# Beginning the second attention's first batch with only its own row maxima done, and putting the second batch's queries and row maxima between the units of the attention

## The chip, the cores and the metric

The kernel runs on one core of a Trainium2 chip. The metric is the device time of one execution in microseconds (us). Five engines each take their own list of instructions in order and are tied together by semaphores: TensorE (PE, matmuls; PEld is its weight loads), VectorE (DVE), ScalarE (ACT), GpSimd (POOL) and SyncE (SP, which issues DMAs). Matmul results land in eight PSUM banks, `ps[:, 0]` to `ps[:, 7]`, of 128 partitions by 512 floats.

## The reference

A two-layer network on `x` (2 batches, 512 tokens, 128 channels) with a context of 2 x 154 rows of 96 channels. Each layer is a gated cross attention and a gated mixture of experts:

```
x = x + tanh(g_xattn[0]) * attention0(ctx, layernorm(x), mask)     # 2 heads of 64, keys: 154 context rows + 512 latents
x = x + tanh(g_ffn[0])   * experts0(layernorm(x))                  # 8 experts, the best 2 of each token, SiLU
x = x + tanh(g_xattn[1]) * attention1(layernorm(x), ctx)           # 16 heads of 8, keys: 154 context rows
x = x + tanh(g_ffn[1])   * experts1(layernorm(x))                  # 12 experts, the best 2, and one shared expert, GELU
```

attention1, which the change is about, is

```
q = (x @ wq + bq); k = (y @ wk + bk); v = (y @ wv + bv)            # each split into 16 heads of 8
attn = softmax(q @ k.T / sqrt(8));  out = (attn @ v) @ wo + bo
```

The softmax subtracts each row's maximum, so the scores are made twice: once by rows of queries to find the maxima, and once transposed, with the maximum already inside the query operand, for the exponential.

## The kernel before

The 1024 tokens are eight tiles of 128, four for each batch (`T = 8`, `TB = 4`). The order of every engine is written out by hand. The stages follow each other: first attention, routing and sorting of tokens to experts, first experts ("first feed-forward"), second attention, routing, second experts.

**A feed-forward's start.** For each batch the tokens are normalised (`variance`, `scale_tokens` on DVE), transposed (`turn_tokens`/`turn_attended` on PE, copied by ACT), multiplied by the router's weights (`route`), DVE chooses two experts a token (`logits`, `choose`), PE counts ranks (`ranks`), DVE makes the slots (`slots`). POOL then writes the token rows to their slots by eight indirect DMAs a batch (`send`, L510), SP loads tiles of sorted tokens back, and PE transposes the first of them (`turn_tile`). While it waits PE runs matmuls whose results nobody reads (`idle`, L759), 12 of them (24 instructions: an fp32 matmul is two) before the first feed-forward and 14 before the second.

**Before the second attention.** DVE adds the experts' results of batch 0 (`combine(0, 0)`), normalises batch 0, does the same for batch 1, and then stages the queries of batch 0 and of batch 1 (L1615 to L1622). PE turns and projects both batches (L754, L1065). Then, for each of the eight tiles, PE turns the queries (`turn_queries` into bank 6), ACT copies them (`q1_turned`), PE makes the row scores (`row_scores1`: four matmuls of 512 columns, L405, into banks 0 to 3, and four of 128, L410, into bank 4 or 5), DVE takes three maxima (L1635 twice, L1640), writes them with the opposite sign into the staged queries (`shifts`, L1628, L1629), PE turns the full queries (bank 7), and ACT copies them (`q1_full`).

**The second attention** (`attend`, 40 units, 20 for each batch). A unit is one score matmul (L1101), one exponential on ACT (L591) and one value matmul (L1111, two instructions). Banks 0 to 3 are a ring of four scores, so PE is two scores ahead. Before, unit 0 waits for all eight tiles' queries and maxima, and three `idle` go ahead of it. Three tasks stand between the units, by the numbers of `PROJECT1, TURN1, ROUTE1 = 26, 33, 37`: the output projection, turning and routing of batch 0. Batch 1's follow after the last unit, among the shared expert's units.

**Powers and roots.** The reciprocal root of the variance is made either by ACT (`root`, then a reciprocal on DVE) or by POOL (`power`, L439). The first attention is `attend` too, with 22 units and a ring of two; its tasks are placed by `PROJECT0, TURN0, ROUTE0`.

## Time and profile before

| | |
|---|---|
| three runs | 398.53, 400.04, 400.11 us; median 400.04 |
| the profiled execution | 399.62 us, of it 397.7 from first to last instruction |
| mean granted TensorE clock | 0.919 of full speed |
| busy | PE 341.6 us, DVE 223.9, ACT 161.9, POOL 124.3 |
| share of the chain that ended last | PE 66%, DVE 22%, DMA 5%, issue 3% |

The chain that ended last is the chain of work followed back from the last instruction. In it PE's own work leads from 103.99 to 182 (first feed-forward), DVE's maxima from 210.43 to 231.84, PE's units from 236.48 to 278.87, and PE again from 324.29 to 382. Times below are us from the span's start; the granted clock is 1.00 at 2.4 GHz and 0.50 at 1.2 GHz. A busy PE isn't always a working one: the pauses that count are those where its row names a releaser in brackets.

### The profile page before, as it was taken

What the parts mean: (1) busy time and instruction counts of PE and PEld (TensorE: products, weight loads), DVE (VectorE), ACT (ScalarE), POOL (GpSimd) and SP (SyncE); (2) the same over time, 40 slices, a digit from 0 to 9 for tenths busy, and PEclk for the clock granted to TensorE, in tenths of its full rate; (3) what the DMA queues carried; (4) which work ended last, traced back from release to release, by engine and by line L of the source; (5) the groups of instructions that cost most, each with busy time, mean ns of one, the idle gap of its engine ahead of it and who ended that gap; (6) DMA issues with size and microseconds to landing.
All of it is one profiled execution on the core that took longest, in us unless ns stands there. A gap on an engine that the chain in (4) does not pass through costs nothing.

```text
span 397.7 us, 6427 instructions
## 1 busy us (share of the span) xinstructions
PE 341.6 (86%) x1900; PEld 261.0 (66%) x1900; DVE 223.9 (56%) x743; ACT 161.9 (41%) x389; POOL 124.3 (31%) x152
## 2 busy tenths in 40 slices
PE   6768999997699999999579879999857899999950
PEld 2546566566259999996367645555546459999940
DVE  7675743675715555451879941365867326666634
ACT  4372534432014554448143335556311026666620
POOL 7164700156593333332000000000072713444430
PEclk9895999998899999999759999999977899999985
DMA  7992000001136999962900000000010127999905
GB/s 230 338 296 65 2 1 2 0 8 51 35 84 220 329 306 322 313 228 64 356 18 2 0 2 0 0 0 2 0 36 22 51 70 262 372 375 346 334 15 154
DMA packets 31937, 52.79 MB, mean 133 GB/s; under 512 B 4026, under 2 KB 23968, under 8 KB 31904
## 3 DMA queue, kind: packets, MB, share of 16 engines
q1 hardware_dynamic: 29280, 48.05, 37.5%
q0 software_dynamic: 2624, 4.34, 3.1%
q8 instruction: 16, 0.26, 0.3%
q14 instruction: 17, 0.14, 0.1%
HBM read 44.04 MB, written 9.51 MB: 135 GB/s over the span
## 4 chain that ended last, share of the span: by engine, by line
PE 66%; DVE 22%; DMA 5%; issue 3%; ACT 2%; POOL 1%; SPq 0%; POOLq 0%; DVEq 0%
PE ps L787 19%; PE ps L800 10%; PE ps L759 9%; PE ps L1111 8%; PE ps L754 5%; DVE mx L1635 4%; PE ps L1014 3%; DVE xres L1234 2%; PE ps L1101 2%; DMA qkv<-ys 2%; DMA wgt<-in_W 2%; PE ps L1005 2%; PE ps L922 1%; PE ps L1006 1%; DVE mx L1545 1%
## 5 line engine op out<-in xcount | busy, mean ns | idle before, releaser
L787 PE MATMUL ps<-xT,wgt 128*128 128x128 f32 x692 | 105.5, 276 | 1.1 <-ACT xT L559 0.5
L787 PEld LDWEIGHTS ps<-xT,wgt 128*128 128x128 f32 x692 | 90.9, 192 | 2.5 <-issue 1.9
L520 POOL DMA_INDIRECT ys<-probs,ids x50 | 49.0, 980 | 81.3 <-DVE probs L1282 42.1
L800 PE MATMUL ps<-wgt,qkv 128*128 128x128 f32 x346 | 67.2, 276 | 0.4 <-DVE qkv L1261 0.2
L759 PE MATMUL ps<-ident 128*128 128x512 f32 (+2 forms) x120 | 51.9, 590 | 5.2 <-DVE ckv L1581 3.5
L800 PEld LDWEIGHTS ps<-wgt,qkv 128*128 128x128 f32 x346 | 52.5, 192 | 0.9 <-DVE qkv L1261 0.4
L591 ACT ACTIVATE probs<-ps 128x512 f32<-128x512 f32 x54 | 31.9, 597 | 38.0 <-PE ps L1006 22.4
L1261 DVE TENSOR_TENSOR qkv<-ps,probs 128x128 f32<-128x128 f32 x92 | 26.8, 292 | 33.4 <-ACT probs L580 33.4
L510 POOL DMA_INDIRECT xs<-zx,pos x32 | 31.3, 977 | 41.6 <-DVE pos L1420 32.5
L1263 DVE SCALAR_TENSOR_TENSOR qkv<-ps,wgt,probs 128x128 f32<-128x128 f32 x81 | 28.4, 350 | 26.4 <-ACT probs L580 23.1
L759 PEld LDWEIGHTS ps<-ident 128*128 128x128 f32 x120 | 25.5, 221 | 26.9 <-issue 19.9
L580 ACT ACTIVATE probs<-ps 128x128 f32<-128x128 f32 x92 | 25.5, 278 | 32.1 <-PE ps L787 30.8
L580 ACT ACTIVATE probs<-ps,wgt 128x128 f32<-128x128 f32 x81 | 29.8, 368 | 21.4 <-PE ps L787 16.2
L439 POOL TENSOR_TENSOR rstd<-rstd,half 128x4 f32<-128x4 f32 x3 | 3.1, 1032 | 107.4 <-DVE rstd L1154 107.3
L1111 PE MATMUL ps<-probs,v_a 128*128 128x512 f32 x64 | 32.6, 594 | 0.2 <-ACT probs L591 0.2
L559 ACT ACTIVATE xT<-ps 128x128 f32<-128x128 f32 x50 | 13.9, 277 | 42.5 <-PE ps L754 41.3
L1204 DVE RECIPROCAL rcp<-ps 64x512 f32<-64x512 f32 x4 | 13.4, 3359 | 20.8 <-PE ps L1111 20.8
L1101 PE MATMUL ps<-q_s,k_a 128*128 128x512 f32 x32 | 23.6, 748 | 0.0
L559 ACT ACTIVATE q_s<-ps 128x512 fp32r<-128x512 f32 (+1 forms) x20 | 11.9, 596 | 27.4 <-PE ps L754 27.4
L1545 DVE TENSOR_REDUCE mx<-ps 128x1 f32<-128x666 f32 x16 | 13.5, 850 | 15.1 <-PE ps L959 15.0
L1014 PE MATMUL ps<-probs,v_a 128*128 128x512 f32 x40 | 21.3, 617 | 0.0
L1635 DVE TENSOR_REDUCE mx<-ps 128x8 f32<-128x1024 f32 x16 | 19.4, 1216 | 1.8 <-PE ps L405 1.8
(248 smaller groups left out, 525.5 us busy)
## 6 DMA issues: line engine op xcount, KB each, us to landing
wgt<-in_W SPq DMA_DIRECT2D x23, 768.0 KB, 5.0
wgt<-in_W SPq DMA_DIRECT2D x27, 643.0 KB, 5.4
xg<-xs SPq DMA_DIRECT2D x50, 68.0 KB, 4.4
qkv<-ys SPq DMA_DIRECT2D x8, 256.0 KB, 3.8
xs<-fill SPq DMA_DIRECT2D x1, 1836.0 KB, 21.4
xs<-fill SPq DMA_DIRECT2D x1, 1564.0 KB, 15.4
ys<-probs,ids POOLq DMA_INDIRECT x50, 5.0
xres<-in_x SPq DMA_DIRECT2D x2, 256.0 KB, 3.4
```

The costliest lines, as they stand in the source:

```text
L510: pool.indirect_dma_start(xs[layer][:, :], bass.IndirectOffsetOnAxis(ap=pos[:, c, t:t + 1], axis=0), zx[:, c, t, :], None).then_inc(q["sen ...
L520: pool.indirect_dma_start(ys[layer][:, :], bass.IndirectOffsetOnAxis(ap=ids[:, g % RY:g % RY + 1], axis=0), yrow(g), None, bounds_check=2 ...
L580: act.activation(gact[:, s % 4, 0:n], ps[:, s % 4, 0:n], L.function, bias=bias)\
L591: act.activation(probs[:, u % 4, :], ps[:, u % ring, :], ACT.Exp, bias=bias_of(u))\
L759: pe.matmul(ps[:, bank, 0:blocks * P].rearrange("p (a k) -> p a k", a=blocks), ident[:, :], ident[:, :].unsqueeze(1).broadcast_to([P, bloc ...
L787: last = pe.matmul(ps[:, s % 4, k * SW:k * SW + L.width_of(job)], w[:, (k * blocks + j) * P:(k * blocks + j + 1) * P], tokens, start=True, ...
L800: last = pe.matmul(ps[:, 4 + job % 2, h * P:(h + 1) * P], hid[:, s % 4, h * P:(h + 1) * P], w, start=(j == 0 and h == 0), stop=(j == block ...
L1014: return pe.matmul(ps[:, 4 + 2 * b + h, :], v_a0[:, 5 * b + block, h, :], p, start=(block == 0 and (b, h) != (1, 1)), stop=(block == 4 and ...
L1101: return pe.matmul(bank, k, q_s1[:, g, b * COLS:(b + 1) * COLS], start=True, stop=True)
L1111: return pe.matmul(ps[:, 4 + 2 * b + a, :], v, p, start=(c == 0 and j == 0), stop=(c == 1 and j == 4))
L1263: ins = dve.scalar_tensor_tensor(out=hid[:, s % 4, 0:n], in0=value, scalar=bias_of(job, blocks + j, blocks), in1=gact[:, s % 4, 0:n], op0= ...
L1635: dve.tensor_reduce(mx[:, t, 4 * g:4 * g + 8], ps[:, g:g + 2, :].rearrange("p g (j k) -> p (g j) k", j=4), AX.X, ALU.max).then_inc(mx1_use ...
```

## The change

Before unit 0 only batch 0 is staged, and only its four tiles' maxima are made. Batch 1's normalising, turning, projecting, staging and row maxima go between units 1 and 17: numbers `TURN_NEXT`, `QUERIES_NEXT`, `FIRST_TURN`, `FIRST_ROWS`, `LAST_FULL`. To free banks, the ring of scores is two instead of four; the interleaved row scores use banks 2 and 3 for two groups at a time, 6 for the last keys, 7 for turned queries. Batch 1's reciprocal root goes from ACT to POOL. The three tasks of batch 0 stand at 24, 29 and 31, and its `ranks` at 37. On DVE `slots` of either batch go ahead of what stood between them and `choose`. In the first attention `PROJECT0`, `TURN0`, `ROUTE0` are one unit earlier, and POOL's first eight sends go ahead of its clearing of `k_a`. The counts of `idle` change: 9 to 10, 6 to 5, 12 to 10, 8 to 11, 3 new ones behind the projection of batch 0, none ahead of unit 0, 3 new short ones ahead of batch 1's turning, and 14 to 6.

```diff
-        PROJECT0, TURN0, ROUTE0 = 14, 19, 20
+        PROJECT0, TURN0, ROUTE0 = 13, 18, 19
-        PROJECT1, TURN1, ROUTE1 = 26, 33, 37
+        PROJECT1, TURN1, ROUTE1, RANKS1 = 24, 29, 31, 37
+        TURN_NEXT, QUERIES_NEXT, FIRST_TURN, FIRST_ROWS, LAST_FULL = 1, 3, 6, 8, 17
...
+        def first_rows1(pe, t):
+            pe.wait_ge(q1_turned, t + 1)
+            pe.wait_ge(mx1_used, 3 * t - 1)
+            for g in range(2):
+                group_scores1(pe, t, g, 2 + g)
+
+        def last_rows1(pe, t):
+            pe.wait_ge(mx1_used, 3 * t + 1)
+            for g in range(2, G1):
+                group_scores1(pe, t, g, g)
+            last_keys1(pe, t, 6)
...
             power(7, rstd[:, 0:TB], half[:, 0:TB])
+            send(0, 0, range(2 * TB))
             pool.wait_ge(pv_done, 22)
             pool.memset(k_a[:, 0:4096].bitcast(F32), 0.0).then_inc(zeroed, 1)
-            send(0, 0, range(2))
-            send(0, 0, range(2, 2 * TB))
             send(0, 1, range(2 * TB))
...
             give_back(0)
+            power(10, rstd[:, TB:T], half[:, 0:TB])
             power(11, rstd[:, 0:TB], half[:, 0:TB])
-            send(1, 0, range(2))
+            send(1, 0, range(4))
             power(12, rstd[:, TB:T], half[:, 0:TB])
-            send(1, 0, range(2, 2 * TB))
+            send(1, 0, range(4, 2 * TB))
...
-            exponentials(40, 22, 4, lambda u: pad1[:, :] if u % 5 == 4 else 0.0,
-                         {TURN1 + 2: lambda: turned_tokens(3, 0, OWN[1][0], 1)})
+            exponentials(40, 22, 2, lambda u: pad1[:, :] if u % 5 == 4 else 0.0,
+                         {TURN_NEXT + 1: lambda: turned_tokens(2, 1, 7),
+                          FIRST_TURN + 1: lambda: turned_queries(4, 7),
+                          FIRST_ROWS + 1: lambda: turned_queries(5, 7),
...
+                          TURN1 + 1: lambda: turned_tokens(3, 0, OWN[1][0], 1)})
...
-            idle(12, 2)
+            idle(10, 2)
             ffn(0, range(LAYERS[0].total + 2), LAYERS[0].tile_units)
...
-            idle(8, 1)
+            idle(11, 1)
+            turn_tokens(2, 0, 0)
+            project_queries(0, 2)
+            idle(3, 1)
...
-            pe.wait_ge(mx1_used, 3 * T - 3)
-            idle(3, 4)
+                if r == 0:
+                    pe.wait_ge(q1_full, TB * (b + 1))
+                    pe.wait_ge(mx1_used, 3 * TB * (b + 1))
...
-            attend(40, 22, 4, scores1, values1,
-                   {PROJECT1: lambda: project_out(0, w1[:, 1, :]), TURN1: lambda: turn_attended(1, 0),
-                    ROUTE1: lambda: route(1, 0, wr1[:, :], E1)})
+            attend(40, 22, 2, scores1, values1,
+                   {TURN_NEXT: lambda: turn_tokens(2, 1, 7), QUERIES_NEXT: lambda: project_queries(1, 6),
+                    FIRST_TURN: lambda: turn_next(4),
+                    FIRST_ROWS: then(lambda: first_rows1(pe, 4), lambda: turn_next(5)),
+                    FIRST_ROWS + 1: lambda: last_rows1(pe, 4),
+                    FIRST_ROWS + 2: then(lambda: first_rows1(pe, 5), lambda: turn_next(6)),
+                    FIRST_ROWS + 3: then(lambda: last_rows1(pe, 5), lambda: full_queries(4)),
...
+                    FIRST_ROWS + 7: then(lambda: last_rows1(pe, 7), lambda: full_queries(6)),
+                    LAST_FULL: lambda: full_queries(7),
+                    PROJECT1: lambda: project_out(0, w1[:, 1, :]), TURN1: lambda: turn_attended(1, 0),
+                    ROUTE1: lambda: route(1, 0, wr1[:, :], E1), RANKS1: lambda: ranks(1, 0, E1)})
-            ranks(1, 0, E1)
...
+            idle(3, 6, 2, HALF)
             turn_attended(1, 1)
...
-            idle(14, 2)
+            idle(6, 2)
...
                 choose(1, 0, E1)
+                slots(1, 0, E1)
                 divide_by_sums(1, 1)
                 ffn(1, range(2), LAYERS[1].shared_units)
-                slots(1, 0, E1)
...
                 choose(1, 1, E1)
+                slots(1, 1, E1)
                 ffn(1, range(4, 6), LAYERS[1].shared_units)
-                slots(1, 1, E1)
                 name_tiles(1, E1)
...
             combine(0, 1)
-            variance(range(TB, T))
-            scale_tokens(range(TB, T), 10, False)
...
+            stage_queries(0, 2)
+            row_maxima1(0)
+            variance(range(TB, T))
+            scale_tokens(range(TB, T), 10)
+            stage_queries(1, 6)
+            row_maxima1(1)
             add_bias(2, b1[:, 3, :])
```

DVE's list between the first feed-forward and the second attention, before. `xres` are the tokens, `qkv`/`stage` the staged queries, `mx` the maxima.

```order
L1234 SCALAR_TENSOR_TENSOR xres<-qkv,comb,xres 128x128 x3
L1142 BN_STATS stats<-xres 128x6 [waits res_done]
L1142 BN_STATS stats<-xres 128x6 x3
L1144 BN_AGGR mv<-stats 128x2 [waits dve_link]
L1144 BN_AGGR mv<-stats 128x2 x3
L1154 TENSOR_SCALAR rstd<-mv 128x4 [waits dve_link]
L1161 RECIPROCAL rstd<-rstd 128x4 [waits rstd_ready]
L1163 TENSOR_SCALAR zx<-xres,mv,rstd 128x128 [waits dve_link]
L1163 TENSOR_SCALAR zx<-xres,mv,rstd 128x128 x3
L1615 SCALAR_TENSOR_TENSOR qkv<-ps,rows 128x4x128 [waits q1_psum,zeroed]
```

The same place after the change:

```order
L1282 SCALAR_TENSOR_TENSOR xres<-qkv,comb,xres 128x128 x3
L1661 SCALAR_TENSOR_TENSOR qkv<-ps,rows 128x4x128 [waits q1_psum,zeroed,res_done]
L1666 CAST stage<-qkv 128x64x8 [waits dve_link]
L1667 CAST stage<-qkv 128x64x8 [waits dve_link]
L1668 TENSOR_TENSOR stage<-qkv,stage 128x64x8
L1683 TENSOR_REDUCE mx<-ps 128x8 [waits mx1_psum] x2
```

Batch 0's staging follows directly on the adding; batch 1's normalising stands behind the fourth tile's maxima.

PE's list in the second attention at units 8 and 9, after the change (before, only score and value matmuls stand there). `q_s,k_a 128x512` of L402 are row scores, L397 those of the last keys, `ident,stage` turned queries, L1140 and L1150 a unit's score and values.

```order
L402 MATMUL ps<-k_a,q_s 128x512 [waits mx1_used,q1_turned]
L402 MATMUL ps<-k_a,q_s 128x512
L783 MATMUL ps<-ident,stage 128x128 [waits q1_full,q1_turned,q1_staged]
L783 MATMUL ps<-ident,stage 128x128 x3
L1140 MATMUL ps<-q_s,k_b 128x512 [waits probs_ready]
L1150 MATMUL ps<-probs,v_a 128x512 [waits probs_ready]
L402 MATMUL ps<-k_a,q_s 128x512 [waits mx1_used]
L402 MATMUL ps<-k_a,q_s 128x512
L397 MATMUL ps<-k_b,q_s 128x128 x4
L1140 MATMUL ps<-q_s,k_a 128x512 [waits probs_ready]
L1150 MATMUL ps<-probs,v_b 128x512 [waits probs_ready]
```

A tile's first two groups of row scores go ahead of one unit's score, and the other two and the last keys ahead of the next unit's.

## Rows read from the trace of the kernel before

**Rows 1.** Timeline of PE, first feed-forward's start: start, length, engine, line, operation, tiles, count.
```profile
79.50 1.06 PE L900 MATMUL ps<-wr,zT 128*128 128x8 f32 x8 [0.31 <-ACT zT L559]
...
93.67 4.52 PE L759 MATMUL ps<-ident 128*128 128x256 f32 x12
...
103.99 12.26 PE L759 MATMUL ps<-ident 128*128 128x512 f32 x24 [3.52 <-DVE ckv L1581]
```

**Rows 2.** Timeline of DVE there, with the idle time before an instruction and its releaser.
```profile
98.69 0.17 DVE L1400 TENSOR_TENSOR small<-ps,small 128x8 f32<-128x8 f32 x1 [1.85 <-PE ps L831]
...
115.08 0.15 DVE L1253 COPY ids<-xg 128x1 uint32<-128x1 uint32 x1 [7.36 <-DMA xg<-xs]
```

**Rows 3.** Timeline of POOL in the same stretch.
```profile
83.00 3.51 POOL L533 MEMSET k_a<- 128x4096 f32 x1 [8.88 <-PE ps L1014]
...
102.02 0.96 POOL L510 DMA_INDIRECT xs<-zx,pos  x1 [4.71 <-DVE pos L1420]
```

**Rows 4.** Stretches: busy time (instructions) of PE, PEld, DVE, ACT, POOL; granted clock; DMA.
```profile
40.00:79.00 39.00, 37.69 (x158) 24.20 (x156) 20.53 (x51) 16.47 (x30) 8.71 (x7) 1.00 0.01 1
...
192.00:194.00 2.00, 0.00 (x0) 0.00 (x0) 1.62 (x11) 0.21 (x1) 0.00 (x0) 0.84 0.93 337
```

**Rows 5.** Timeline of PE between the first feed-forward and the second attention.
```profile
196.07 2.07 PE L1065 MATMUL ps<-w,zT 128*128 128x128 f32 x8 [0.69 <-ACT zT L559]
...
232.32 0.66 PE L754 MATMUL ps<-ident,stage 128*128 128x128 f32 x4 [1.39 <-DVE stage L1629]
...
236.48 1.12 PE L1111 MATMUL ps<-probs,v_a 128*128 128x512 f32 x2 [0.22 <-ACT probs L591]
```

**Rows 6.** Timeline of DVE in the same stretch.
```profile
197.12 0.87 DVE L1142 BATCH_NORM_STATS2 stats<-xres 128x6 f32<-128x128 f32 x4
...
200.12 0.68 DVE L1615 SCALAR_TENSOR_TENSOR qkv<-ps,rows 128x512 f32<-128x512 f32 x1
...
201.64 0.68 DVE L1622 TENSOR_TENSOR stage<-qkv,stage 128x512 fp32r<-128x512 f32 x1
...
207.10 2.35 DVE L1635 TENSOR_REDUCE mx<-ps 128x8 f32<-128x1024 f32 x2 [1.36 <-PE ps L405]
...
210.43 1.23 DVE L1635 TENSOR_REDUCE mx<-ps 128x8 f32<-128x1024 f32 x1 [0.47 <-PE ps L405]
...
231.26 0.58 DVE L1640 TENSOR_REDUCE mx<-ps 128x16 f32<-128x416 f32 x1
```

**Rows 7.** Timeline of ACT, one exponential of the second attention.
```profile
237.87 0.60 ACT L591 ACTIVATE probs<-ps 128x512 f32<-128x512 f32 x1 [0.47 <-PE ps L1101]
```

**Rows 8.** Chain that ended last, second attention: start, length, engine, line, count.
```profile
265.66 0.23 PE ps L1101
...
265.89 0.86 PE ps L1111 x2
...
273.27 0.44 PE ps L754 x4
```

**Rows 9.** The page's costliest groups, first attention's values: busy, mean ns | idle before.
```profile
L1014 PE MATMUL ps<-probs,v_a 128*128 128x512 f32 x40 | 21.3, 617 | 0.0
```

**Rows 10.** Timeline of DVE between the second attention and the last feed-forward.
```profile
286.94 0.19 DVE L1383 TENSOR_TENSOR small<-ps,fixed 128x36 f32<-128x36 f32 x1
...
289.53 0.75 DVE L1211 SCALAR_TENSOR_TENSOR xres<-ps,tg,xres 128x512 f32<-128x512 f32 x1
...
300.59 0.21 DVE L1354 TENSOR_TENSOR hot_all<-small 128x48 fp32r<-128x48 f32 x1
...
304.35 0.16 DVE L1400 TENSOR_TENSOR small<-ps,small 128x12 f32<-128x12 f32 x1
...
320.87 0.15 DVE L1253 COPY ids<-xg 128x1 uint32<-128x1 uint32 x1 [0.54 <-DMA xg<-xs]
```

**Rows 11.** Timeline of PE in that stretch.
```profile
295.68 1.88 PE L900 MATMUL ps<-wr,zT 128*128 128x12 f32 x8 [0.69 <-ACT zT L559]
...
311.38 12.91 PE L759 MATMUL ps<-ident 128*128 128x512 f32 x28
```

More of the change, by code:

```diff
@@ L390, in mx_bank, with last_keys1, group_scores1 @@
             return 4 if n in (0, 2) else 2
+        def last_keys1(pe, t, bank):
+            b = t // TB
+            for g in range(G1):
+                last = pe.matmul(ps[:, bank, g * P:(g + 1) * P], q_s1[:, g, t * P:(t + 1) * P],
+                                 k_b1[:, b, g, :], start=True, stop=True)
+            last.then_inc(mx1_psum, 1)
+        def group_scores1(pe, t, g, bank):
+            pe.matmul(ps[:, bank, :], q_s1[:, g, t * P:(t + 1) * P],
+                      k_a1[:, t // TB, g, :, :].rearrange("p j k -> p (j k)"), start=True, stop=True)\
+                .then_inc(mx1_psum, 1)
         def row_scores1(pe, t, between):
[L395 removed]
             pe.wait_ge(q1_turned, t + 1)
[L397 removed]
+            for g in range(G1):
                 if g == 2:
                     between()
[L400 removed]
+                if t >= 1:
                     pe.wait_ge(mx1_used, 3 * (t - 1) + g // 2 + 1)
[L402 to L412 removed]
+                group_scores1(pe, t, g, g)
+            if t >= 2:
+                pe.wait_ge(mx1_used, 3 * (t - 1))
+            last_keys1(pe, t, 4 + t % 2)
+        def first_rows1(pe, t):
[6 more added lines that the diff above has]
+            for g in range(2, G1):
+                group_scores1(pe, t, g, g)
+            last_keys1(pe, t, 6)
         @block.gpsimd
@@ L713, in _ @@
             root(9, rstd[:, 0:TB])
+            table(4, ACT.Exp)
             turned_tokens(2, 0, 0)
-            root(10, rstd[:, TB:T])
-            table(4, ACT.Exp)
-            turned_tokens(2, 1, 1)
             act.wait_ge(zeroed, 7)
@@ L1056, in _, with project_queries @@
                 turn_keys1(i)
-            idle(8, 1)
-            pe.wait_ge(k1_ready, 2)
-            for m in range(2):
-                turn_tokens(2, m, m)
+            idle(11, 1)
+            def project_queries(m, bank):
                 pe.wait_ge(zT_ready, 4 + m + 1)
                 for t in range(TB * m, TB * m + TB):
-                    last = pe.matmul(ps[:, 2 + m, t % TB * P:(t % TB + 1) * P], zT[:, t * P:(t + 1) * P],
+                    last = pe.matmul(ps[:, bank, t % TB * P:(t % TB + 1) * P], zT[:, t * P:(t + 1) * P],
                                      w1[:, 0, :], start=True, stop=True)
                 last.then_inc(q1_psum, 1)
-            pe.wait_ge(k1_ready, 4)
             def turn_queries(t, bank, done):
@@ L1079, in full_queries @@
                     pe.wait_ge(q1_full, t)
+                if t >= TB:
+                    pe.wait_ge(q1_turned, min(t + 3, T))
                 turn_queries(t, 7, q1_full_psum)
-            for t in range(T):
-                pe.wait_ge(q1_staged, t // 4 + 1)
+            pe.wait_ge(k1_ready, 2)
+            turn_tokens(2, 0, 0)
+            project_queries(0, 2)
+            idle(3, 1)
+            pe.wait_ge(k1_ready, 4)
+            for t in range(TB):
+                pe.wait_ge(q1_staged, 1)
                 if t >= 1:
@@ L1607, in _, with stage_queries @@
             combine(0, 1)
[L1608 to L1609 removed]
             dve.wait_ge(zeroed, 5)
[L1612 removed]
+            def stage_queries(m, bank):
                 dve.wait_ge(q1_psum, m + 1)
                 dst = qkv[:, 4 * m:4 * m + 4, 0:P]
[L1615 removed]
+                do(dve.scalar_tensor_tensor(out=dst, in0=ps[:, bank, :].rearrange("p (t c) -> p t c", t=4),
                                             scalar=HD1 ** -0.5, in1=b1[:, 0, :].unsqueeze(1).broadcast_to([P, 4, P]),
```

97 lines of the change are left out of this document (47 added, 50 removed).

## The prediction

> **What bounds the kernel now.** I read the chain that ended last first, then the timelines of PE and DVE around its changes of engine, then the stretches with their granted clock. Four pieces matter.
>
> The first feed-forward starts when PE's unread matmuls end, not when its first tokens land. The tile landed at 115.08, where DVE copies its indices [rows 2]; the 24 instructions of `idle` ran until 103.99 + 12.26 = 116.25 [rows 1]. Ahead of that DVE stood 1.85 us for PE's ranks [rows 2], which were queued behind twelve unread instructions (93.67 to 98.19, .37 us each) [rows 1].
>
> Before the second attention DVE is the bound. Its maxima run from 207.10 to 231.26 + .58 = 231.84 [rows 6]: the first tile 210.43 - 207.10 = 3.33, the others (231.84 - 210.43)/7 = 3.06 each. They start late: batch 0's queries are staged from 200.12 on, behind batch 1's normalising (197.12 to 200.12) [rows 6], and PE ran at half clock, which was granted from late in 192 to 194 on (mean .84) [rows 4].
>
> In the second attention PE is the bound: score .23 and two value instructions .86 make a unit of 1.09 [rows 8], longer than one exponential of .60 [rows 7].
>
> Behind it the chain goes through DVE, POOL's sends and the landing of the first tile at 320.87 [rows 10], but PE's 28 unread instructions run until 311.38 + 12.91 = 324.29 [rows 11]: 3.4 us nobody needs.
>
> **A. The first feed-forward's start: 3.0 us earlier.** The tasks of the first attention move one unit; the router's matmuls no longer wait the .31 us for ACT [rows 1]. The routing of batch 0 could come 1.3 to 1.6 us earlier, but its ranks stay behind the last units, so I take 1.2. One `idle` less ahead of the second ranks is two instructions of .37, .7 us. So the sends and the tile's landing come 1.9 earlier, at 113.2. `idle` 12 to 10 takes four instructions of 12.26/24 = .51 [rows 1], 2.0 us, so it ends at 116.25 - 1.9 - 2.0 = 112.3, before the tile; PE starts at 113.2 instead of 116.25. The cover that can go: POOL's clearing of 3.51 us moves between its two sets of sends, where POOL stood idle for 4.71 [rows 3]. That fits with 1.2 to spare; if the second set were ready 1.9 earlier and the first only 1.2, .5 remains. Bounds: 1.2 (only the unread matmuls' overshoot) to 3.6.
>
> **B. First value matmul of the second attention: 20.1 us earlier.** Staging can start at 197.12, if PE's projection of batch 0 is done; at half clock it ended at 196.07 + 2.07 = 198.14 [rows 5], at full clock it would end a microsecond earlier. Eleven `idle` instead of eight reach some 2.6 us further into PE's pause, and three more follow the projection, so I take full clock. Staging lasts 2.2 (200.12 to 201.64 + .68 [rows 6]) to 199.3; turning .66 with its tail [rows 5], ACT's copy .60 (an ACT pass over 512 columns [rows 7]), the next tile's turning .44 and two row scores of .23 [rows 8] with some .15 of tail: first maximum at 201.6 instead of 207.10. Four tiles of maxima: 2.35 + .5 for the first, 3 x 3.06 for the rest, to 213.6. Then as before: PE's turning at 232.32 stood .48 behind the last maximum and took .66 [rows 5], the copy .60: 215.4. A score, an exponential and their handing over, .95 in all, lead to the first values at 216.4. Before, these started at 236.48 [rows 5], held up by the three `idle` of which nothing is left.
>
> **C. The second attention is 12.6 us longer.** PE is its bound, so whatever is put between the units counts in full. For each of four tiles: two turnings of .44, four row scores of .23 and four matmuls of 128 columns, the size of a turning, at most .44 [rows 8]: 2.2, in all 8.9. Batch 1's turning .44, its projection half of 2.07 [rows 5], 1.0. `ranks`, formerly behind the last unit, some .5 (fewer columns than the eight router matmuls of 1.06 [rows 1]). Together 10.8.
>
> Waits: at unit 1 PE needs batch 1's tokens. DVE begins their normalising at 214.1; it took 3.0 with ACT's root, and POOL instead adds under 1 us (its short instructions take .96 [rows 3]), so 217.9, while unit 0's values end at 217.3: .6 us. Behind PE there stand the next scores, and ACT's exponential waits for them. Unit 2 then waits for ACT, which copies the tokens before its exponential: .2. The output projection at unit 24 needs both sums of batch 0 divided, which DVE begins only after the last maxima: about .5. At unit 30 ACT copies the tokens twice before its exponential: .5. The eight places with row scores I cost at nothing but work: between a tile's first two groups and the next two PE has .44 + .23 + .86 = 1.5 us of its own, and DVE's maximum (2.35/2 [rows 6]) with both hand-overs takes 1.4. That is thin: bounds 0 to 1.2 us at each of the eight. So 1.8 of waits, and the last unit ends 20.1 - 12.6 = 7.5 earlier.
>
> **D. From the last unit to the last feed-forward: 10.1 us less.** DVE's `slots` of batch 0, from 286.94 to 289.53 [rows 10], leaves the stretch between the last division and the adding of the attention (2.6, of which I take 2.3, since the projection is awaited instead). PE's pause ahead of batch 1's tokens is shortened by the three short `idle` and by those 2.3 us; I take full clock, where eight router matmuls need 1.06 [rows 1] instead of 1.88 [rows 11], and the turning as much less: 1.5 us. `slots` of batch 1 had its ranks asked for at 300.59 + .21 and began at 304.35 [rows 10], behind four expert matmul groups at half clock; directly behind the choice and at full clock I leave .7 of these 3.55: 2.9. And 14 `idle` to 6: PE waits for the tile instead of for itself, 324.29 - 320.87 = 3.4. Cover that can go: POOL's four late sends of batch 0 now follow batch 1's power; at .96 each [rows 3] and a little between them they need some 5 us, and from the adding to the second `slots`, 304.35 - 289.53 = 14.8 before, some 9 are left.
>
> **The sum.** 3.0 + 20.1 - 12.6 + 10.1 = 20.6. The profiled execution's 399.62 less this is 379.0; the median of the runs shown lies .4 above that execution, so I predict 379.5.
>
> **Rivals.**
> *1. Half clock before the maxima.* In the stretch 192 to 194 the clock fell while PE had nothing [rows 4]; PE's turning there is spread over DVE's tokens. If it falls again, the three `idle` behind the projection take 5.1 instead of 2.6 and the projection a microsecond more: turning at 203.3 instead of 199.4, 3.9 us lost, 383.4. For it: that pause shrinks to about 1 us of nothing, but then come waits of .7. Against: PE has more work there than before. .20.
> *2. Half clock at batch 1's routing.* The 1.5 of D is gone and the expert matmuls ahead of the ranks take 2.6 more: 4.1 lost, 383.6. .12.
> *3. PE and DVE take turns at the row scores.* The thin .1 of part C is not there, and each of eight places waits up to 1.2: 9.6 lost, 389. For it: before the change DVE, not PE, sets the pace of the maxima, and PE stood 1.39 for it at the end [rows 5]. .08.
> *4. Slower than before: a ring of two makes each unit serial.* If a unit's values waited for its own score and exponential, a unit would be .23 + .60 + .86 and some .1 of hand-over, 1.79 instead of 1.09: .70 x 40 = 28 lost, 407. It decides from 20.6/.70 = 29 of the 40 units. Against: the first attention has a ring of two, and its 40 value instructions waited 0.0 in all [rows 9]. .02.
> *5. The clock alternates in the units.* If short pauses between groups let the clock fall for half of the 54 us of PE's work in the lengthened attention, 27 us are lost: 406. The first attention, also with a ring of two and row maxima between its units, kept 1.00 over 40 to 79 [rows 4]. The Trainium skill (TensorE: Matmul & The Clock Gate, "A second HAM failure mode: psum-queue depth-cycling") describes a kernel that went round PSUM banks and paused briefly between groups, and whose clock alternated for it; by that rule this change would lose what the paragraph says, and the row of the first attention speaks against it. .02.
>
> **How the numbers follow.** My forecast has .56; its own range is 377 to 382.5, from the bounds of A (.6 less to 1.8 more) and from the waits in C, of which none or all could come and some 1 us more. Rivals 1 and 2 lie at 383 to 384 and, both together, at 388. The range that leaves out about 2 in 10 is thus 376 to 387: rivals 3, 4 and 5 and a little of the low end are outside. A difference of .5% (2 us) is about what a measurement of this kernel tells from none. Faster: .56 + .20 + .12 + .08 less a remainder, .95; slower .04 (rivals 4 and 5); the same .01.
>
> **What would show it.** A: the first DVE copy of indices near 113 and PE's first expert matmul right behind it, with no unread matmul between. B: staging right behind the adding, first maximum near 201.6 - 3.0 = 198.6 in the new trace's own time, granted clock 1.00 from 190 to 215, first values 23 us earlier than 236.48. C: the stretch from the first to the last values 12.6 longer, value matmuls without releasers except at units 1, 2, 24 and 30. D: DVE's `slots` between `choose` and the last reciprocal, router matmuls at 1.06, unread matmuls that end before the tile lands. I am wrong if the row-score places show PE idle behind DVE, if the clock row shows .50 after 190 or after 280, or if units take more than 1.1 us where nothing stands between them.

## The result, and the profile after

The changed kernel took 387.14 us (median of 4 runs, 384.66 to 388.45), the kernel before 399.28 beside it: a ratio of .970, 95% interval .9625 to .9775. It is faster, by 12 us where 20.6 were forecast, and .14 us outside the range. (Ratios leave out runs over 1.5% above the fastest of their kernel, medians don't.) The profiled execution after took 384.66 us, span 382.6, against 399.62 and 397.7.

I cut both traces at the same events: the second pair of value matmuls of the first attention, the first expert matmul of the first feed-forward, the turning of batch 0's tokens ahead of the second attention, the first and the last value matmul there, the first expert matmul of the last feed-forward, and the last matmul.

| stretch | before | after | gain | forecast |
|---|---|---|---|---|
| to the second pair of values of the first attention (nothing of the change ahead of it) | 40.79 | 38.62 | 2.2 | 0 |
| from there to the first expert matmul (A) | 76.04 | 73.06 | 3.0 | 3.0 |
| first feed-forward to token turning | 77.40 | 76.98 | .4 | 0 |
| turning to first second-attention value (B) | 42.25 | 23.22 | 19.0 | 20.1 |
| first to last value (C) | 44.25 | 60.23 | -16.0 | -12.6 |
| last value to first expert matmul (D) | 44.08 | 35.90 | 8.2 | 10.1 |
| last feed-forward | 58.20 | 60.06 | -1.9 | 0 |

The gains add up to 14.9; the two profiled executions differ by 15.0. The first row lies ahead of every edit, so the change itself gave 12.7 by these stages; the medians say 12.1.

*A.* PE's and DVE's rows at the first feed-forward, and POOL's sends; they answer to [rows 1 to 3]. Columns: start, time, engine, line, operation, tiles, count, idle before and who ended it.

```profile
99.84 10.55 PE L788 MATMUL ps<-ident 128*128 128x512 f32 x20 [3.52 <-DVE ckv L1629]
110.89 0.33 PE L783 MATMUL ps<-ident,xg 128*128 128x128 f32 x1 [0.50 <-DMA xg<-xs]
111.68 1.13 PE L816 MATMUL ps<-xT,wgt 128*128 128x128 f32 x8 [0.46 <-ACT xT L578]
```
```profile
110.94 0.15 DVE L1301 COPY ids<-xg 128x1 uint32<-128x1 uint32 x1 [7.38 <-DMA xg<-xs]
```
```profile
92.62 0.95 POOL L529 DMA_INDIRECT xs<-zx,pos  x1 [0.30 <-issue]
93.57 3.54 POOL L553 MEMSET k_a<- 128x4096 f32 x1
97.87 0.96 POOL L529 DMA_INDIRECT xs<-zx,pos  x1 [0.77 <-DVE pos L1468]
```

PE's unread matmuls end at 110.39, and PE then waits .50 for the landing, as forecast. The clearing of k_a fits between the sends with .77 to spare.

*B.* DVE's staging and maxima, then PE ahead of unit 0; they answer to [rows 5, 6].

```profile
191.67 0.69 DVE L1661 SCALAR_TENSOR_TENSOR qkv<-ps,rows 128x512 f32<-128x512 f32 x1
196.56 2.36 DVE L1683 TENSOR_REDUCE mx<-ps 128x8 f32<-128x1024 f32 x2 [2.68 <-PE ps L402]
207.97 0.58 DVE L1689 TENSOR_REDUCE mx<-ps 128x16 f32<-128x416 f32 x1
```
```profile
206.99 0.66 PE L783 MATMUL ps<-ident,stage 128*128 128x128 f32 x4 [0.81 <-DVE stage L1675]
209.03 0.66 PE L783 MATMUL ps<-ident,stage 128*128 128x128 f32 x4 [1.39 <-DVE stage L1675]
210.42 1.19 PE L1140 MATMUL ps<-q_s,k_a 128*128 128x512 f32 x2 [0.73 <-issue]
211.88 2.07 PE L1150 MATMUL ps<-probs,v_a 128*128 128x512 f32 x2 [0.26 <-ACT probs L610]
```

The waits of .81 and 1.39 stood there before too, and the one of .73 was covered by the three `idle`. What is new is the first values' 2.07 instead of 1.12 [rows 5]. The stretches tell why (columns: window, length, busy time with counts of PE, PE's loads, DVE, ACT and POOL, granted clock, DMA share, GB/s). First the kernel before, where the three blocks and the first scores ran, then the changed one:

```profile
234.00:236.00 2.00, 2.00 (x7) 0.95 (x5) 0.00 (x0) 0.17 (x1) 0.00 (x0) 1.00 0.00 0
```
```profile
204.00:208.00 4.00, 2.65 (x16) 1.82 (x15) 3.97 (x7) 0.91 (x2) 0.00 (x0) 1.00 0.00 0
208.00:210.00 2.00, 0.66 (x4) 0.42 (x4) 1.90 (x11) 0.56 (x2) 0.00 (x0) 0.98 0.00 0
210.00:212.00 2.00, 1.32 (x3) 0.63 (x3) 0.80 (x6) 1.10 (x3) 1.04 (x1) 0.50 0.01 4
214.00:216.00 2.00, 2.00 (x8) 1.39 (x6) 0.00 (x0) 1.08 (x2) 0.00 (x0) 0.50 0.00 0
220.00:260.00 40.00, 39.39 (x155) 23.15 (x154) 26.60 (x42) 20.05 (x35) 1.01 (x1) 1.00 0.00 0
```

The clock is full through staging and maxima. The first maximum comes 7.90 behind the turning, where the forecast has 7.4 (201.6 less 194.23). The clock falls to half (1.2 GHz) at 210, after two microseconds in which PE worked .66, and is back between 216 and 217.

*C.* PE's waits between the units, all of them (the timeline names no other); before there was nothing between the units but projection, turning and routing [rows 8].

```profile
239.74 0.73 PE L402 MATMUL ps<-k_a,q_s 128*128 128x512 f32 x2 [0.23 <-DVE mx L1683]
252.19 1.05 PE L918 MATMUL ps<-w,zT 128*128 128x128 f32 x7 [0.38 <-DVE zT L1253]
260.91 1.12 PE L1150 MATMUL ps<-probs,v_a 128*128 128x512 f32 x2 [0.37 <-ACT probs L610]
```

*D.* DVE's `slots` of batch 0 (between the units now) and of batch 1, and the landing; then PE. They answer to [rows 10, 11].

```profile
269.98 0.19 DVE L1431 TENSOR_TENSOR small<-ps,fixed 128x36 f32<-128x36 f32 x1 [2.54 <-issue]
290.46 0.17 DVE L1448 TENSOR_TENSOR small<-ps,small 128x12 f32<-128x12 f32 x1 [0.83 <-PE ps L860]
307.10 0.15 DVE L1301 COPY ids<-xg 128x1 uint32<-128x1 uint32 x1 [0.65 <-DMA xg<-xs]
```
```profile
277.46 1.47 PE L918 MATMUL ps<-w,zT 128*128 128x128 f32 x8 [2.50 <-DVE zT L1253]
278.72 1.91 PE L816 MATMUL ps<-zT,wsh 128*128 128x256 f32 x4
285.33 1.06 PE L929 MATMUL ps<-wr,zT 128*128 128x12 f32 x8 [0.69 <-ACT zT L578]
298.12 5.32 PE L788 MATMUL ps<-ident 128*128 128x512 f32 x12
307.12 0.48 PE L783 MATMUL ps<-ident,xg 128*128 128x128 f32 x1 [3.69 <-DMA xg<-xs]
308.01 1.20 PE L816 MATMUL ps<-xT,wgt 128*128 128x128 f32 x4 [0.41 <-issue]
```

The unread matmuls end at 303.44, the tile is turned at 307.12. Behind that wait of 3.69 the last feed-forward starts at half clock: its first four expert matmuls take 1.20, later ones .61, where the first four took .68 in the kernel before. Half clock is also granted behind the 2.50 us wait for the second projection (1.56 before): four expert matmuls take 1.91 there instead of 1.13. The row of the kernel before, and the clock after at both places:

```profile
324.81 0.68 PE L787 MATMUL ps<-xT,wgt 128*128 128x128 f32 x4 [0.41 <-issue]
```
```profile
278.00:280.00 2.00, 2.00 (x9) 1.73 (x8) 1.32 (x4) 0.00 (x0) 0.00 (x0) 0.54 0.11 35
308.00:310.00 2.00, 1.99 (x9) 2.00 (x10) 0.35 (x1) 0.54 (x2) 0.00 (x0) 0.50 0.57 146
```

### The profile page after: what moved, and what is told of

It is laid out like the page before. It is cut to its first block, busy times and chain, and to the rows that moved or that the text cites. A ratio compares the mean times of both kernels' runs of the same rounds, so it can differ in the third digit from the quotient of the medians.

```text
span 382.6 us, 6408 instructions
## 1 busy us (share of the span) xinstructions
PE 330.4 (86%) x1892; PEld 253.1 (66%) x1892; DVE 223.8 (58%) x742; ACT 160.9 (42%) x388; POOL 125.2 (33%) x153
## 4 chain that ended last, share of the span: by engine, by line
PE 61%; DVE 18%; POOL 7%; DMA 6%; issue 5%; ACT 2%; SPq 0%; POOLq 0%; DVEq 0%; ACTq 0%
PE ps L816 21%; PE ps L829 10%; PE ps L1150 7%; POOL xs L529 6%; PE ps L783 5%; PE ps L1043 3%; DVE mx L1683 3%; DVE rcp L1252 3%; PE ps L1140 2%; DVE xres L1282 2%; DMA qkv<-ys 2%; PE ps L788 2%; PE ps L1034 2%; PE ps L951 1%; DVE mx L1593 1%
## 5 line engine op out<-in xcount | busy, mean ns | idle before, releaser
L816 PE MATMUL ps<-xT,wgt 128*128 128x128 f32 x692 | 107.1, 279 | 0.9 <-ACT xT L578 0.5
L816 PEld LDWEIGHTS ps<-xT,wgt 128*128 128x128 f32 x692 | 92.6, 195 | 1.3 <-issue 1.3
L788 PE MATMUL ps<-ident 128*128 128x512 f32 (+2 forms) x112 | 46.4, 571 | 5.2 <-DVE ckv L1629 3.5
L1309 DVE TENSOR_TENSOR qkv<-ps,probs 128x128 f32<-128x128 f32 x92 | 26.8, 292 | 31.6 <-ACT probs L599 31.6
L788 PEld LDWEIGHTS ps<-ident 128*128 128x128 f32 x112 | 23.3, 218 | 23.0 <-issue 16.1
L458 POOL TENSOR_TENSOR rstd<-rstd,half 128x4 f32<-128x4 f32 x4 | 4.1, 1024 | 102.1 <-DVE rstd L1202 102.1
L1150 PE MATMUL ps<-probs,v_a 128*128 128x512 f32 x64 | 35.0, 629 | 0.6 <-ACT probs L610 0.6
L1140 PE MATMUL ps<-q_s,k_a 128*128 128x512 f32 x32 | 21.5, 677 | 0.7 <-issue 0.7
L1043 PE MATMUL ps<-probs,v_a 128*128 128x512 f32 x40 | 20.4, 594 | 0.0
L1150 PEld LDWEIGHTS ps<-probs,v_a 128*128 128x128 f32 x64 | 12.2, 198 | 8.5 <-ACT probs L610 6.8
```

The source lines that it names most:

```text
L788: pe.matmul(ps[:, bank, at:at + blocks * P].rearrange("p (a k) -> p a k", a=blocks), ident[:, :], ident[:, :].unsqueeze(1).broadcast_to([P ...
L816: last = pe.matmul(ps[:, s % 4, k * SW:k * SW + L.width_of(job)], w[:, (k * blocks + j) * P:(k * blocks + j + 1) * P], tokens, start=True, ...
L1043: return pe.matmul(ps[:, 4 + 2 * b + h, :], v_a0[:, 5 * b + block, h, :], p, start=(block == 0 and (b, h) != (1, 1)), stop=(block == 4 and ...
L1140: return pe.matmul(bank, k, q_s1[:, g, b * COLS:(b + 1) * COLS], start=True, stop=True)
L1150: return pe.matmul(ps[:, 4 + 2 * b + a, :], v, p, start=(c == 0 and j == 0), stop=(c == 1 and j == 4))
```

## The experiments

They ran in four groups, each beside the kernel before (its medians 398.22, 398.71, 398.73 and 399.88). The stages of each kernel's one profile, as cut above (batch 1's router matmuls divide D in two):

| kernel | ratio to before | turning to first value | first to last value | to router | to expert matmul | last feed-forward |
|---|---|---|---|---|---|---|
| before | | 42.25 | 44.25 | 14.95 | 29.13 | 58.20 |
| after_again | .962 (.958 to .967) | 23.19 | 60.34 | 13.21 | 22.54 | 60.52 |
| fill_waits | .962 (.959 to .966) | 22.90 | 57.98 | 13.24 | 23.78 | 58.21 |
| idle_back | .968 (.966 to .970) | 24.51 | 57.98 | 12.34 | 23.84 | 61.44 |
| fill_long | .955 (.947 to .964) | 22.92 | 59.50 | 13.21 | 22.43 | 59.64 |
| fill_short | .963 (.954 to .972) | 23.56 | 58.16 | 12.33 | 23.83 | 60.70 |
| before_no_idle | .999 (.996 to 1.003) | 40.58 | 45.41 | 14.95 | 29.11 | 58.39 |
| last_ten | .963 (.960 to .966) | 23.19 | 60.17 | 13.21 | 24.41 | 58.19 |
| before_last_six | .995 (.991 to .998) | 42.22 | 44.26 | 14.95 | 26.08 | 60.24 |
| before_ring_two | 1.003 (1.000 to 1.005) | 42.83 | 45.00 | 14.80 | 29.04 | 58.11 |
| hold_clock | .949 (.944 to .955) | 22.91 | 57.98 | 12.33 | 22.64 | 58.66 |
| hold_clock_again | .951 (.944 to .957) | 22.91 | 57.97 | 12.33 | 22.66 | 59.59 |
| hold_first | .953 (.947 to .958) | 24.45 | 58.00 | 12.33 | 23.80 | 58.33 |

Whole times scatter by several us from run to run. First to last value repeats within .2 (44.25 or 44.26 in five profiles of the kernel before with and without other edits, 57.97 to 58.00 in five with fills or blocks, 60.17 to 60.34 in three without), and there I go by the stage. Turning to first value does not repeat in the kernel before: 41.78 to 43.39 in profiles in which no edit touches it.

**The changed kernel again.**

> The changed kernel once more, as the measure for the three kernels run beside it. Expected 387 us, 12 under the kernel before, with a granted clock near .50 for some 6 us from just ahead of unit 0 of the second attention (210 to 216 in the profile taken first), and again near .55 in the first 3 to 4 us of the last feed-forward. If these stretches came by chance in the one profile and not from the program, the clock here is 1.00 in them and the reason for the missing 8 us is another.

386.54 us (median), 60.34 from first to last value, half clock around unit 0 and at the last feed-forward again. The stretches are of the program, not of one run; this profile is of the longest of its six runs (388.76), the first one was of the shortest of four.

**Unit 0.** Fills in the three waits:

```
 row_scores1(pe, TB - 1, ...)
+idle(1, 6, 2)
 full_queries(TB - 2)
+idle(1, 6)
+idle(1, 6, 1)
 full_queries(TB - 1)
+idle(1, 6, 2)
```

> The changed kernel, with TensorE's three waits ahead of unit 0 (0.81, 1.39 and 0.73 us) filled with idle matmuls of 0.43, 1.07 and 0.43 us that write a free bank. Theory 1, that the clock falls there because the three idle blocks of the kernel before are gone: granted clock 1.00 from 208 to 220, first value matmuls 1.1 instead of 2.07, the last unit 2.4 to 2.9 us earlier, the time 2 to 3 us under the changed kernel beside it. Rival, that the second attention is 16.1 instead of 12.6 us longer because of the work and waits between its units: the time within 0.5 us of the changed kernel beside it.

The fill_waits profile, ahead of unit 0 and behind:

```profile
208.00:210.00 2.00, 1.25 (x4) 0.59 (x4) 0.80 (x7) 1.40 (x3) 1.04 (x1) 1.00 0.00 0
210.00:212.00 2.00, 2.00 (x10) 1.15 (x8) 0.70 (x3) 0.83 (x3) 0.00 (x0) 1.00 0.00 0
```

First to last value 57.98: 2.25 less than the changed kernel's 60.23, and .3 less ahead of it. That is theory 1; the rival (work and waits between the units) has no room for it. The whole time fell by 4 us in the medians (382.29 against 386.54), by nothing in the ratios, so only the stages show it.

The idle blocks of before put back (`+idle(3, 6)` behind `full_queries(TB - 1)`):

> The changed kernel, with the three idle blocks of the kernel before put back behind the fourth tile's full queries, right ahead of unit 0; the waits of 0.81 and 1.39 us ahead of them stay empty. Theory 1 (the idle blocks themselves held the clock): 1.00 from 208 to 220; the units win the 2.4 to 2.9 us of half clock, and start 2.0 us later (2.74 of idle less the wait of 0.73 that they cover), so that the time is 0.4 to 0.9 us under the changed kernel beside it. Rival (work and waits between the units): 2.0 us over it. Third possibility, that the empty waits already bring the clock down: it falls during the idle blocks, and the time is 2 to 4 us over.

The units win the same 2.25 and start 1.3 later; .96 net by these two stages, just over the .4 to .9 forecast, and not seen in the whole time (.968 against .962). Here the two empty waits did not bring the clock down, with the blocks right behind them. Only the middle fill (`idle(1, 6)`, `idle(1, 6, 1)`), and only the outer two:

> The changed kernel with only the longest of the three waits ahead of unit 0 (1.39 us) filled, with 1.07 us of idle matmuls; 0.81 and 0.73 us stay empty. If what counts is how much of the whole stretch from 206 to 210.5 is empty, half of it is now filled: clock 1.00 from 208 to 220 and 58.0 us from first to last value matmul. If every one of the waits counts: .50 again and 60.2 us.

> The counterpart: the two short waits (0.81 and 0.73 us) filled with 0.43 us each, the 1.39 us empty. If the longest wait decides: .50 from about 210 and 60.2 us from first to last value matmul. If the sum of the empty time decides, this fill (0.86 us) is about as good as the other (1.07 us): 1.00 and 58.0 us.

Neither theory holds in these profiles: the clock fell in both, for some 3 us instead of nearly 7, in fill_long behind unit 0 (59.50), in fill_short ahead of it (58.16, but .65 later at the first value). fill_long's profile is of the longest of its five runs (387.56, the others 379.50 to 380.82), so it doesn't tell what the others did.

```profile
214.00:216.00 2.00, 1.04 (x6) 0.40 (x3) 0.95 (x8) 1.02 (x2) 0.90 (x1) 1.00 0.02 4
218.00:220.00 2.00, 2.00 (x8) 1.38 (x6) 0.00 (x0) 1.09 (x2) 0.00 (x0) 0.50 0.00 0
```
```profile
206.00:208.00 2.00, 2.00 (x8) 1.33 (x6) 0.95 (x8) 0.60 (x1) 0.90 (x1) 0.50 0.02 4
210.00:212.00 2.00, 2.00 (x10) 1.23 (x9) 0.00 (x0) 1.12 (x3) 0.00 (x0) 1.00 0.00 0
```

And the kernel before without its blocks there (`-idle(3, 4)`):

> The kernel before without its three idle blocks ahead of unit 0 of the second attention, and nothing else. By the prediction's part B, which counts their removal as a gain of which nothing is left: unit 0 starts 2.0 us earlier (2.74 of idle, less the wait of 0.73 that they cover), the units take the same 44.25 us from first to last value matmul, and the time is 2.0 us under the kernel before. If the idle blocks pay for themselves by the clock: .50 for 6 us from just ahead of unit 0, 46.5 us from first to last value matmul (2.25 more, as with and without filled waits in the changed kernel), the time the same within 0.7 us.

1.67 gained ahead of the first value, 1.16 lost behind it, the time unchanged. The first number needs a closer cut, from the last turning of queries to the first value: 2.65 without the blocks, and with them 4.16 in three profiles (before, before_first, before_last_six) but 5.85 in three others (before_first_again, before_first_held, before_ring_two). There the blocks ran at half clock themselves, 4.44 instead of 2.74, and the units behind them at full clock (before_first_again, then before):

```profile
230.05 4.44 PE L758 MATMUL ps<-ident 128*128 128x512 f32 x6
```
```profile
232.82 2.74 PE L759 MATMUL ps<-ident 128*128 128x512 f32 x6
```

So where the blocks don't hold the clock, they take its fall on themselves, in place of the units. Without them, less the 1.16, .35 is gained over the one case and 2.0 over the other. The stretches of before_no_idle:

```profile
232.00:234.00 2.00, 1.27 (x4) 0.63 (x3) 0.56 (x1) 1.16 (x3) 0.00 (x0) 0.76 0.03 8
234.00:236.00 2.00, 2.00 (x4) 0.88 (x4) 0.00 (x0) 1.02 (x3) 0.00 (x0) 0.50 0.00 0
```

So the half clock there does not need the change's new order: in this profile it reaches the units as soon as the three blocks are gone.

**The last feed-forward.** In the changed kernel `idle(6, 2)` to `idle(10, 2)`; in the kernel before `idle(14, 2)` to `idle(6, 2)`.

> The changed kernel, with 10 idle blocks instead of 6 ahead of the last feed-forward: at 0.85 us each they end 3.4 us later, at about 306.8 where the tile lands at 307.1, so TensorE waits some 0.3 us instead of 3.69. Theory 1 (six were too few to hold the clock): granted clock 1.00 in the first 4 us of the last feed-forward instead of .55, its length 58 instead of 60 us, the time 1.7 to 2.1 us under the changed kernel beside it. Rival, that the feed-forward's start is slow for its weights' or tiles' sake: the time the same within 0.4 us.

The feed-forward is 1.87 shorter, as theory 1 has it, but starts 1.73 later: here the blocks themselves ran at half clock at first.

```profile
298.71 10.24 PE L788 MATMUL ps<-ident 128*128 128x512 f32 x20
308.79 0.27 PE L783 MATMUL ps<-ident,xg 128*128 128x128 f32 x1
```

They end at 308.95, and the tile's indices were copied at 306.72. The two nearly cancel, and the whole time is the same (.963 against .962).

> The kernel before with 6 idle blocks instead of 14 ahead of the last feed-forward, and nothing else. By the prediction's sum, in which a shorter idle stretch only uncovers the tile's landing (its ids copy at 320.87, the turn at 324.12): 3.3 us off. By what the changed kernel showed, a feed-forward that starts at half clock behind 3.7 us without a matmul and is 2 us longer for it: 1.0 to 1.4 us off.

The stage ahead shrinks by 3.05, the feed-forward grows by 2.04: 1.0 net, not 3.3. The whole time fell by 2.0 (.6 to 3.5), an interval that holds both cases; the profile decides:

```profile
305.59 6.01 PE L759 MATMUL ps<-ident 128*128 128x512 f32 x12
315.09 0.47 PE L754 MATMUL ps<-ident,xg 128*128 128x128 f32 x1 [3.48 <-DMA xg<-xs]
315.98 1.19 PE L787 MATMUL ps<-xT,wgt 128*128 128x128 f32 x4 [0.41 <-issue]
```
```profile
315.00:318.00 3.00, 2.50 (x10) 2.24 (x11) 0.51 (x2) 0.81 (x3) 0.00 (x0) 0.50 0.60 155
```

In fill_waits, which has the same six blocks, PE stood only 2.28 ahead of the tile, since part of the blocks ran at half clock, and the feed-forward started at 1.00 and took 58.21.

**The ring of two**, alone in the kernel before (`attend(40, 22, 2, ...)`, and ACT's ring):

> The kernel before with the second attention's scores in a ring of two banks instead of four, and nothing else. If the ring of two serializes the units (a score waits for the exponential of the unit two before): first to last value matmul well over the 45.0 us of the kernel before, up to 64 at 1.6 us a unit; if it makes the granted clock change between its levels within the units, some 60 and a clock between .5 and 1. If the pair of score and values (1.09 us) hides the exponential of 0.60, as the prediction says: the same 45.0 within 0.5, and the time of the kernel before within 1 us.

45.00 instead of 44.25 (which is what the kernel before has, not the 45.0 that I wrote), a little over the .5 I allowed, and the time 1.05 us higher in the medians (the ratio's interval touches 1): neither serial units nor a clock that alternates, it was 1.00 from 240 to 284. Of these .75, .31 are at the last two units, where PE is one score ahead instead of two.

**All of it held.** The fills of fill_waits, and

```
 ffn(1, range(2), ...)
+idle(5, 3, 2)
 project_out(1, w1[:, 1, :])
 ffn(1, range(2, 4), ...)
-idle(3, 6, 2, HALF)
+idle(1, 6, 2, HALF)
...
-idle(6, 2)
+idle(8, 2)
```

> The changed kernel with the filled waits ahead of unit 0, and the same at the two other places: 8 idle blocks ahead of the last feed-forward instead of 6, five short idle blocks (2.1 us) in the 2.50 us wait ahead of the second projection, and one short block instead of three ahead of batch 1's tile turn. If the clock explains the missing 8 us: 1.00 from 208 to the end of the last feed-forward's start; from first to last value matmul 58.0 us as with the filled waits (60.2 without), last value matmul to first router matmul 12.0 instead of 13.2, router to the last feed-forward 22.5, that one 58.2 instead of 60.1: 5 to 6 us under the changed kernel's 386.5, about 381. If the gain was lost to waits and not to the clock: 384 to 387.

> The same without those two, as the measure: 380 us, the first value matmul to the first expert matmul 75.6 or 78.8, as the clock falls.

379.97 and 382.95 us (in hold_clock_again's last feed-forward PE waits 1.05 us at 335.23 for an expert's weights, at full clock); ratios .949 and .951, both intervals below those of after_again (.962) and of the first result (.970). From first to last value 57.98, to the router .9 less. The fill isn't the whole reason for this .9: idle_back and fill_short have 12.34 and 12.33 without it, behind the same wait of 2.50, where the clock stayed at 1.00. By stages hold_clock has 4.9 us less than after, behind the turning. Its ratio is the lowest, but the intervals of hold_first and fill_long overlap it. PE and the landing there:

```profile
295.24 8.46 PE L788 MATMUL ps<-ident 128*128 128x512 f32 x16
304.22 0.68 PE L816 MATMUL ps<-xT,wgt 128*128 128x128 f32 x4 [0.41 <-issue]
```
```profile
303.24 0.15 DVE L1306 COPY ids<-xg 128x1 uint32<-128x1 uint32 x1 [0.54 <-DMA xg<-xs]
```
```profile
272.00:282.00 10.00, 7.97 (x45) 6.23 (x43) 8.29 (x22) 2.49 (x5) 5.23 (x6) 1.00 0.08 29
304.00:308.00 4.00, 3.78 (x33) 3.78 (x34) 1.56 (x6) 2.37 (x8) 0.00 (x0) 1.00 0.41 101
```

Between the two, from 292 to 298, the clock was .50 here too, under the last shared experts and the first blocks; the blocks took that up, and the feed-forward behind them started at 1.00.

**The first feed-forward's start alone**, in the kernel before:

```
-PROJECT0, TURN0, ROUTE0 = 14, 19, 20
+PROJECT0, TURN0, ROUTE0 = 13, 18, 19
-idle(9, 0, 2) ... idle(6, 0, 2) ... idle(12, 2)
+idle(10, 0, 2) ... idle(5, 0, 2) ... idle(10, 2)
-memset(k_a); send(0, 0, range(2)); send(0, 0, range(2, 2 * TB))
+send(0, 0, range(2 * TB)); memset(k_a)
```

> The kernel before with the change's edits around the first feed-forward alone: projection, turn and routing one unit earlier, the sends of batch 0 ahead of the clearing of k_a, idle blocks 10, 5 and 10 instead of 9, 6 and 12. By the prediction's part A: the first expert matmul 3.0 us earlier and nothing given back behind it, so 3.0 us under the kernel before. Rival: the second idle stretch is too short as the last one was, the first feed-forward starts at half clock and takes back up to 2 us; then 1 us under it.

> The kernel before with the edits around the first feed-forward alone, for a second profile of that stretch: in the first one the clock was .50 from 89 to 105, longer than in any other kernel, and the first expert matmul came 79.4 us behind the first value matmul of the first attention, against 80.3 before and 75.6 in five of the six profiles with the whole change. If part A stands by itself: 75.6 to 77.3 here. If it needs the rest of the change: 79 again.

Then with `idle(12, 0, 2)` ahead of batch 1's tile turn and `idle(1, 0, 2)` ahead of its routing, in the kernel before with part A alone and in hold_clock:

> The kernel before with the edits around the first feed-forward alone, and the two waits there filled: 12 short idle blocks instead of 10 ahead of batch 1's tile turn (they end 0.9 us later, in a wait of 1.03), and one between turn and routing (0.43 in 0.69). If the clock at that routing decides what part A is worth: router matmuls 1.06 instead of 1.87, the first expert matmul 75.6 us behind the first value matmul of the first attention (79.4 and 78.9 without the fill, 80.3 before). If part A needs the rest of the change: 78.9 again.

> The changed kernel with all its fills (ahead of unit 0, the second projection and the last feed-forward) and these two as well. If the clock at the first feed-forward's routing is what makes the time of the changed kernel scatter (381 to 389): the first expert matmul 75.6 us behind the first value matmul, the time 378 to 380 and its runs closer together. If the scatter is from the start of the program, whose first value matmul comes between 31.7 and 36.5: the same 380 as without them, as scattered.

From the first value matmul to the first expert matmul: 80.31 before, 79.37, 78.88 and 76.87 in before_first, its second profile and before_first_held. That measure also holds a stretch of half clock, up to 39.8 in the profile before, which no edit touches, so I cut at the second pair of values, as in the table of stages. From there to batch 1's tile turn: 50.26 to 50.32 in the four profiles without part A, 48.73 to 48.77 in all thirteen with it, so 1.6 less whatever else is changed. From the turn to the first expert matmul it goes with the clock at batch 1's routing, with and without part A: at full clock (1.06 us for the eight router matmuls) 25.7 without it (before, before_ring_two) and 24.2 to 24.3 with it (after and five others, unfilled), at half clock (1.87 or 1.88; 1.59 in before_first) 26.8 and 27.2 without it (before_last_six, before_no_idle) and 25.7 to 25.9 with it (before_first, its second profile, after_again, fill_long, hold_clock_again). With the waits filled it is 23.67 and 23.68 (before_first_held, hold_first), and the router matmuls take 1.06. The second profile without fill and the one with fill:

```profile
90.58 1.87 PE L899 MATMUL ps<-wr,zT 128*128 128x8 f32 x8 [0.69 <-ACT zT L558]
```
```profile
89.15 1.06 PE L899 MATMUL ps<-wr,zT 128*128 128x8 f32 x8 [0.25 <-ACT zT L558]
```

So part A stands by itself: from the second pair of values 74.62 and 74.59 against 77.11 and 77.46, 2.5 to 2.9 less at half clock, much as the 3.0 with the whole change at full clock. The clock at that routing is another matter: it moves the kernel by 1.1 to 1.7 with part A or without, it fell in two of the four profiles without part A and in five of the eleven with it and unfilled, and the fills gain another .5 over the best of these. The whole times say more than the stages (before_first .986, .980 to .992, 5 us in the medians; its second run, a single one, none; before_first_held .984, .978 to .989, 6 us), since the start of the program differs: the first value matmul came at 36.52 in the profile before and at 32.63, 35.90 and 34.31 here, between 31.74 and 36.52 over all profiles, without an edit ahead of it. hold_first is not better than hold_clock (381.94 us): in its profile it wins 2.2 at the routing over hold_clock_again and loses 2.3 in the first feed-forward, where PE waits .90, .60 and .23 for experts' weights at full clock, and 1.5 from turning to first value (24.45), where its clock fell between 192 and 196.

## Why the prediction was right or wrong

**A**: right in size (3.0; 2.5 to 2.9 alone in the kernel before, at half clock), and in its steps: sends earlier, no unread matmul ahead of the tile, the clearing between the sends. It did not see the clock at the second routing, which moves the kernel by 1.1 to 1.7 with A or without and which the program does not hold.

**B**: 19.0 of 20.1; some .5 of the difference is there at the first maximum already. Rival 1 did not come: 1.00 from 190 to 209 without a break. The failing sentence is the last one, "the three `idle` of which nothing is left". Their 2.74 us, less the wait of .73, were counted as pure gain of 2.0; they kept the half clock away from the units, by holding the clock or by running at half of it themselves. Their removal is worth .35 or 2.0 in the kernel before, as the blocks ran, and costs 1.0 in the changed one (idle_back's two stages, of one profile). The prediction's own sign of being wrong, .50 after 190, is what the rows show at 210.

**C**: 16.0 instead of 12.6. 2.25 of the excess of 3.4 is that half clock (fill_waits, idle_back and hold_clock: 57.98). The waits were fewer than forecast (.98 instead of 1.8; .94 in fill_waits), and rival 3 did not come. With the clock held 13.7 remain, 1.1 over the forecast. Counted from value matmul to value matmul in hold_clock, against 1.09 for a bare unit, the units with turnings and row scores take 10.0 instead of 8.9 (.22 of it the one wait there), the last two units .3 more, as with the ring of two alone, and other places .5 more; the forecast's .8 of waits at units 1 and 2 did not come.

**D**: 8.2 instead of 10.1. `slots` of batch 0 and of batch 1 went as said: add and route without the first, the second .83 behind its ranks instead of 3.55. "14 `idle` to 6: 3.4" was nearly right for the tile (3.05 in before_last_six; PE waits for it) and wrong for the time: the feed-forward behind it pays 1.9 to 2.0 back (after and before_last_six). The second projection's half clock costs .9 more (13.22 to 12.33 in hold_clock). The wait of 2.50 ahead of it was not priced.

Rival 2 (half clock at batch 1's routing) did not come there, the router matmuls took 1.06, but at the second projection, 278 to 282. Rivals 4 and 5 did not: 45.00 with the ring of two alone, 1.00 over 220 to 260 in the changed kernel. The rule cited with rival 5 (Trainium skill, TensorE: Matmul & The Clock Gate, "A second HAM failure mode: psum-queue depth-cycling") is not borne out in this form of the loop.

So the sign and the mechanism of the new order were right, and the size was off by 8 us mostly because the unread matmuls were priced as pure delay. With the fills the changed order gives 18.7 and 16.9 us in the medians, 17.8 on the mean (some 20 by the ratios), where the sum said 20.6. Some 5 of the missing 8 are the clock (4.9 by hold_clock's stages, 5.7 by the medians, 5.0 by the ratios beside after_again). Of these, the 2.25 at unit 0 came back in all four profiles with the three waits filled; the last feed-forward started at full clock in all four with more blocks (last_ten, the two of hold_clock, hold_first), and once with six (fill_waits); the .9 at the second projection came back in all three with the fill and in two of seven without. The rest is B (.8), C (1.1) and D (1.0) by hold_clock's stages.

## What to carry over

An unread matmul has two prices: what it delays, and what the work behind it loses when it is gone. Before taking one away, ask what PE does in the wait that it covered, read the clock in the stretch right behind, and try moving the block into the wait (ahead of the semaphore) rather than dropping it: at unit 0 the four profiles with all three waits filled have full clock and 57.97 to 58.00. Compare kernels by stages cut at the same events, since whole times here scatter by more than most of these edits are worth, and look in several profiles whether a stage repeats before taking a difference from two.

## What the runs showed that I had not expected

The length of one wait doesn't tell whether the clock falls. Around unit 0 it fell with waits of .81, 1.39 and .73, none of them long; with the first two and blocks behind them it fell under the blocks in three profiles of the kernel before, and in three others and in idle_back it didn't. Ahead of the second projection PE waited 2.50 in seven profiles of the changed kernel: the clock fell in five, and in idle_back and fill_short it didn't. Ahead of the last feed-forward it fell behind 3.48 to 3.69 in all five profiles with such a wait (after, after_again, idle_back, before_last_six, fill_short), stayed behind 2.28 (fill_waits) and 1.79 (hold_first), and yet fell behind 1.25 in fill_long (.73 in 311 to 314). The dips also differ in length: some 3 us in fill_long, fill_short and before_no_idle at unit 0, nearly 7 in after. What settles it these runs don't say.
